# Edge network: both widened keep tiles in PSUM for 8 features at a time, two product tiles in turn

### Which function is being tuned?

```python
xs = concat([x[src, :8], x[dst, :8]])                    # 16 scalars
xv = concat([x[src, 8:], x[dst, 8:]]).reshape(E, 16, 3)  # 16 vectors
h  = sqrt(2) * relu(emb @ W1 / sqrt(10))                 # 16 gains
w  = (h @ W2 / 4).reshape(E, 7, 16, 8)                   # weights of each edge
...                                                      # einsums of xs, xv, directions with w
edge_ftr = concat([tanh(s_out), tanh(gates) * v_out]) * norm
return segment_sum(edge_ftr, dst, num_segments=N)        # 32 features
```

### What does the change do?

Both widened keeps become PSUM tiles for 8 features (one bank each) in place of SBUF tiles for 32. All four quarters of a scan read the same 8 rows. ScalarE widens to 8 features. To make room there are two product tiles in place of three. They are used in turn, so that the third product of a block uses the tile of its first, and TensorE's waits on `s_pr` follow: the second product tile of a block waits for one more product of VectorE than before, and so does the third.

```diff
         t3 = ph.sb("t3", [P, SG, 16, 3])
         hx = [ph.sb(f"hx{k}", [P, D, SG + 1]) for k in range(2)]
         rx = [ph.sb(f"rx{k}", [P, D, SG + 1]) for k in range(2)]
-        keep_h, keep_r = ph.sb("keep_h", [P, D, SG + 1]), ph.sb("keep_r", [P, D, SG + 1])
+        keep_h, keep_r = ph.ps("keep_h", [P, 8, SG + 1]), ph.ps("keep_r", [P, 8, SG + 1])
         fT = [ph.sb(f"fT{k}", [FW, BE]) for k in range(2)]
         hk = [ph.sb(f"hk{k}", [P, BE]) for k in range(2)]
         pr = [[ph.sb(f"pr{k}_{j}", [P, 2, BE]) for j in range(3)] for k in range(2)]
 ...
         o = [ph.sb(f"o{k}", [P, SG, NOUT]) for k in range(2)]
         u3 = ph.sb("u3", [P, SG, MOUT, 3])
         res = [ph.sb(f"res{k}", [P, SG, D]) for k in range(2)]
-        pp = [ph.ps(f"pp{k}", [P, 2, BE]) for k in range(3)]
+        pp = [ph.ps(f"pp{k}", [P, 2, BE]) for k in range(2)]
         px, py = ph.ps("px", [P, BE]), ph.ps("py", [P, BE])
         names = ("in", "hx", "xs", "rk", "rx", "cp", "emb", "dt", "F", "Fused", "of", "res", "out", "free")
         s_in, s_hx, s_xs, s_rk, s_rx, s_cp, s_emb, s_dt, s_F, s_Fu, s_of, s_res, s_out, s_free = ([ph.sem(f"{x}{k}") for k in range(2)] for x in names)
 ...
                     if n == 0:
                         v.wait_ge(s_hx[k], i + 1)
                         st.step(v.tensor_copy(hx[k][:, :, 0], hx[1 - k][:, :, SG]))
-                    st.did(v.tensor_tensor_scan(quarter(hx[k], n), quarter(keep_h, n), quarter(hx[k], n), 0.0, ALU.mult, ALU.add))
+                    st.did(v.tensor_tensor_scan(quarter(hx[k], n), quarter(keep_h, 0), quarter(hx[k], n), 0.0, ALU.mult, ALU.add))
                     if n == 3:
                         st.settle()
                         v.sem_inc(s_xs[k], 1)
 ...
                         v.wait_ge(s_h, q + 2)
                         v.wait_ge(s_S, q + 1)
                     v.wait_ge(s_P, 6 * q + 2 * j + 2)
-                    v.tensor_tensor(pr[x][j][:], pp[j][:], hk[x][:].unsqueeze(1).to_broadcast([P, 2, BE]), ALU.mult).then_inc(s_pr, 1)
+                    v.tensor_tensor(pr[x][j][:], pp[(x + j) % 2][:], hk[x][:].unsqueeze(1).to_broadcast([P, 2, BE]), ALU.mult).then_inc(s_pr, 1)
 
                 def outputs(i, k, part):
 
 ...
                         st.settle()
                         v.sem_inc(s_of[k], 1)
                         v.wait_ge(s_rk[k], i + 1)
-                    st.did(v.tensor_tensor_scan(quarter(rx[k], n), quarter(keep_r, n), quarter(rx[k], n), 0.0, ALU.mult, ALU.add))
+                    st.did(v.tensor_tensor_scan(quarter(rx[k], n), quarter(keep_r, 0), quarter(rx[k], n), 0.0, ALU.mult, ALU.add))
                     if n == 3:
                         st.settle()
                         v.sem_inc(s_rx[k], 1)
 ...
                             pe.sem_inc(s_Fu[k], 1)
                             transposes(*following(i, k), 0)
                         pe.wait_ge(s_fT, q + 2)
-                        pe.wait_ge(s_pr, 3 * q + 2)
                         for j in range(4):
-                            spread(x, pp[j // 2][:, j % 2, :], j, 0).then_inc(s_P, 1)
+                            if j % 2 == 0:
+                                pe.wait_ge(s_pr, 3 * q + j // 2 + 2)
+                            spread(x, pp[(x + j // 2) % 2][:, j % 2, :], j, 0).then_inc(s_P, 1)
                         if old:
                             back(q - 2)
-                        pe.wait_ge(s_pr, 3 * q + 3)
+                        pe.wait_ge(s_pr, 3 * q + 4)
                         for j in range(2):
-                            spread(x, pp[2][:, j, :], j, 1).then_inc(s_P, 1)
+                            spread(x, pp[x][:, j, :], j, 1).then_inc(s_P, 1)
                         if new:
                             pe.wait_ge(s_fT, q + 3)
                             gains(q + 1, 1 - x)
 ...
 
                 def wide_keep(out, t):
 
-                    return act.copy(out[:, :, 1:], O.keep[:, bass.ds(t * SG, SG)].unsqueeze(1).to_broadcast([P, D, SG]))
+                    return act.copy(out[:, :, 1:], O.keep[:, bass.ds(t * SG, SG)].unsqueeze(1).to_broadcast([P, 8, SG]))
 
                 def turn_rows(i, k):
```

### What did one profiled run look like?

How to read it: one execution, slowest core, us unless ns; L and a number is a source line. 1 busy time by engine, 2 the same in 40 slices (tenths; PEclk the granted TensorE clock), 3 DMA queues, 4 the chain that set the end, 5 groups by cost and what they waited for, 6 DMA issues and landing times. The chain is left out here.

```text
span 10836.3 us, 100198 instructions
## 1 busy us (share of the span) xinstructions
PE 4343.2 (40%) x23880; PEld 2587.4 (24%) x23880; DVE 6170.5 (57%) x15269; ACT 2784.5 (26%) x5786; POOL 7845.8 (72%) x7564
## 2 busy tenths in 40 slices
PE   3556773001333333300012999999981111111142
PEld 3445552000222222200011333333320111111121
DVE  8998883062555555528853999999972111111154
ACT  0001220040111111104741666666650000000043
POOL 5777777766777777766977777777757777777726
PEclk9999999999999999999999999999995555555575
DMA  6724442151222222233641222222211111111154
GB/s 215 234 27 98 109 111 56 18 201 37 67 64 67 63 67 63 68 134 146 237 158 28 39 40 40 40 40 40 40 30 28 37 34 37 37 34 37 37 190 137
DMA packets 801867, 862.30 MB, mean 80 GB/s; under 512 B 570870, under 2 KB 683391, under 8 KB 788637
## 3 DMA queue, kind: packets, MB, share of 16 engines
q1 hardware_dynamic: 519498, 467.41, 14.3%
q0 software_dynamic: 231360, 145.15, 7.9%
q10 hardware_dynamic: 50802, 247.85, 6.2%
HBM read 472.16 MB, written 399.63 MB: 80 GB/s over the span
## 5 line engine op out<-in xcount | busy, mean ns | idle before, releaser
L611 POOL DMA_INDIRECT net_g_st<-tab,net_g_ix x1568 | 1652.8, 1054 | 522.1 <-issue 498.4
L1084 POOL DMA_INDIRECT perm<-pm_buf,pm_ix x1568 | 1520.9, 970 | 526.9 <-issue 496.4
L611 POOL DMA_INDIRECT sort_g_st<-table_rows,sort_g_ix x1568 | 1490.5, 951 | 507.2 <-issue 504.0
L611 POOL DMA_INDIRECT z_g_st<-tabB,z_g_ix x1568 | 1481.6, 945 | 513.5 <-issue 499.9
L1324 DVE TENSOR_TENSOR net_pr<-net_pp,net_hk 128x1024 f32<-128x1024 f32 x1176 | 1411.4, 1213 | 190.1 <-PE net_pp L1430 119.8
L1721 DVE TENSOR_TENSOR_SCAN z_a<-keep_s,z_a 128x28 f32<-128x28 f32 x1760 | 317.9, 259 | 1602.7 <-DMA z_a<-fill_s 1602.4
L558 PE MATMUL pm_rk_look<-pm_rk_run_sb,pm_rk_oh_hi_t 98*128 98x128 f32 x1568 | 571.2, 488 | 1182.4 <-DVE pm_rk_before L515 1167.1
L1745 PE MATMUL z_pz<-ident,z_g_st 128*128 128x128 f32 x784 | 233.5, 397 | 1805.6 <-DMA z_g_st<-tabB,z_g_ix 1805.6
L1430 PE MATMUL net_pp<-net_fT,wall 32*128 32x512 f32 x4704 | 898.7, 644 | 28.4 <-DVE net_pr L1324 26.4
L1439 PE MATMUL net_py<-net_pr,sel 128*32 128x512 f32 x4704 | 765.2, 613 | 0.7 <-ACT net_o L1580 0.7
L558 PEld LDWEIGHTS pm_rk_look<-pm_rk_run_sb,pm_rk_oh_hi_t 98*128 98x128 f32 x1568 | 411.2, 323 | 1263.0 <-DVE pm_rk_before L515 1261.4
(11 more groups left out here) (450 smaller groups left out, 11724.9 us busy)
## 6 DMA issues: line engine op xcount, KB each, us to landing
rowsS<-ws_row SPq DMA_DIRECT2D x56, 1848.0 KB
fill_d<-sort_zero ACTq DMA_DIRECT2D x73, 784.0 KB
sort_rk_krow<-key_rows ACTq DMA_DIRECT2D x56, 896.0 KB
pm_rk_krow<-key_rows ACTq DMA_DIRECT2D x56, 896.0 KB
fill_s<-sort_zero ACTq DMA_DIRECT2D x38, 784.0 KB
unpack_in<-perm SPq DMA_DIRECT2D x8, 3724.0 KB
ws_in<-perm SPq DMA_DIRECT2D x56, 532.0 KB, 7.3
pm_in<-fill_d SPq DMA_DIRECT2D x56, 504.0 KB
```

The source lines that it names most:

```text
L611: g.indirect_dma_start(S.st[k][:, j, :], None, S.table, bass.IndirectOffsetOnAxis(ap=S.ix[k][:, j:j + 1], axis=0)).then_inc(S.s_rows[k], 16)
L1084: g.indirect_dma_start(out, bass.IndirectOffsetOnAxis(ap=ix[k][:, j:j + 1], axis=0), buf[k][:, j, :], None).then_inc(s_put[k], 16)
```

### How fast was the old version?

| | |
|---|---|
| time, median of 3 runs | 10833.33 us (10830.12 to 10834.07) |
| profiled execution, its time | 10837.97 us |
| its span | 10836.3 us |
| products of the edge network, first start to last start | 5917.9 to 8081.2 us, for 56 stages |
| in 7200 to 8100 us: busy PE, DVE, ACT, POOL | 846.39, 814.17, 574.57, 628.54 us |
| granted TensorE clock there | 0.98 of full |
| mean GpSimd instruction of a gather: edge network, last layer | 1054, 945 ns |
| idle time ahead of them, for 1568 | 522.1, 513.5 us |

### What was predicted before the run?

VectorE and TensorE were to be the limit, in a ring: 6 x 5.98 + 6.96 = 42.8 us a stage in place of 38.6, times 56, 237 us more. Predicted: 11065 us, between 10950 and 11125 in 8 cases of 10.

### Faster or slower?

Change in run time: +2.8%.

After the change the kernel takes 11140.25 us (median of 4 runs, 11128.43 to 11147.39), against 10831.73 us before (4 runs): a ratio of 1.0284, 95% interval 1.0268 to 1.0300. It is 308 us slower. The profiled execution took 11128.43 us against 10837.97, so 290 us are to be found in the traces; the other 18 us are spread between runs (the profiled run after lies 12 us under its median, the one before 6 us above).

A forecast was written before the change was run, and what follows sets the result against it.

The forecast's parts named there:

- GpSimd sets the pace before (38.6 us a stage): Edge network, kernel before: 28 gathers at 1.377 us, 38.6 us a stage, were said to set the pace of its 56 stages.
- PSUM keeps take the stretching off the gathers, 2 to 3 us a stage: GpSimd's gathers in the edge network: with the keeps in PSUM, most stretching under VectorE's scans goes, 2 to 3 us a stage.
- The third fill waits for the first product and closes a ring: TensorE's queue in the edge network: the third fill waits for the block's first product, closing a ring of 5.98 us a block.
- The block with the dot products takes 6.96 us and hides the ring: Edge network's block with the dot products: VectorE takes 6.96 us from first product to first product, which hides the ring.
- The sum, 5.98 us a block and 42.8 us a stage, 237 us in all: Edge network: 6 x 5.98 + 6.96 = 42.8 us a stage in place of 38.6, times 56 stages: 237 us more.
- The link from the third fill to the sums: Term of the ring in TensorE's queue: the sums come 1.07 us behind the third fill.
- The range: Whole kernel: a time between 10950 and 11125 us in 8 cases of 10, around the predicted 11065 us.

### Why the forecast of a slowdown held, and its size did not

The main cause is a wait. With two product tiles the third fill of a block goes into the tile of its first product, and so has to wait until VectorE has read it. TensorE works its queue in order; behind this fill stand the sums, the transposes and the fills for the next block, whose first product VectorE waits for in turn. That closes a ring of 6.05 us a block, in six of the seven blocks of a stage. With this wait alone put into the kernel before, which kept its three tiles and its SBUF keeps, the kernel took 11162.84 us, a ratio of 1.0305 (1.0285 to 1.0326); the whole change brought 1.0284 (1.0268 to 1.0300). With the keeps put back to SBUF and the two tiles left, it took 11134.47 us, as slow as with the keeps in PSUM.

The forecast was 11065 us, between 10950 and 11125; measured were 11140. Point by point:

- **GpSimd sets the pace before (38.6 us a stage).** Right. With two of its 28 gathers a stage left out, the kernel before became 80 us faster, and a stage took 37.1 us.
- **PSUM keeps take the stretching off the gathers, 2 to 3 us a stage.** Too large, though the number looks right. The mean fell from 1058 to 951 ns, and 28 x 0.107 is 3.0 us; but with two product tiles and the keeps in SBUF it was 988 ns, so the keeps themselves took off 28 x 0.037 = 1.0 us, and the rest came with the ring. The forecast had put all the long gathers, up to 1.36 us, down to VectorE's scans. In the trace before, VectorE's elementwise operations between SBUF tiles (for the dot products and the outputs) hold gathers up as well, which then take as long as 1.65 us, and the change leaves these tiles where they are. From 6200 to 7900 us, 1700 us or 44 stages, the gathers took 141 us more than 0.944 us each; 65 us of it fell on those that overlapped a scan, 1.5 us a stage, and 76 us on those that overlapped such an elementwise operation. The relief brought no time, as GpSimd now waits 317.9 of 1700 us.
- **The third fill waits for the first product and closes a ring.** Right; the links are those that the trace shows, one of them a little longer than was put down (below). When the transposes (0.59 us) were taken out of the ring by another order in TensorE's queue, it shrank to 5.46 us and the kernel to 10943.69 us, 196 us less, with the same two tiles.
- **The block with the dot products takes 6.96 us and hides the ring.** Right: 6.97.
- **The sum, 5.98 us a block and 42.8 us a stage, 237 us in all.** This step failed: it came out too small, at 237 us for 308. Two terms were off, one mis-sized and one put at nothing. The link from the third fill to the sums was taken from one block of the trace before as 1.07 us; it is 1.14 in nearly every block after, where the fill starts straight out of a wait (the gains matmul beside it starts 0.09 us after it and not 0.02), and 6 x 0.07 us x 56 is about 24 us. And the sum took every stage to be alike, while 14 of the 55 intervals from stage to stage were 1.65 us longer, as TensorE fell to half its clock in them (last section): another 23 us in the profiled run. The start and the end of the phase account for the 6 us or so that are left of its 290. The other 18 of the 308 are spread between runs: the profiled run was the fastest of the four after, 12 us under the median, and the one before 6 us above its median. How many stages ran at half clock in the runs without a profile is not known; with the same two tiles and the keeps in SBUF it was 28 of 55 in a run of 11151.03 us, so it may well be the 12 us.
- **The range.** Its upper end lay 60 us above the forecast and 15 us under the result, though the sum already stood on a ring without any slack, on which every small lateness counts 336 times. With the order of the queue as it was there was hardly anything to make the ring shorter and much to make it longer; the range should have reached further up than down. (The sum itself, 10833 + 237, gives 11070 us and not 11065.)

### What carries over to other kernels?

Before a buffer of a rotation is given away, write down the queue of the engine that fills it, and walk once around: product, wait, fill, and all that stands behind this fill in the same queue until the next product. If the way around is longer than the present pace, the buffer was not spare, however little the engines wait for it before. And ask first how far ahead of the next one the present limit is: here TensorE and VectorE stood only 1.5 us a stage behind GpSimd, so that no relief of GpSimd, however large, could have brought more than some 80 us. A number that comes out as forecast is not yet its cause either: the gathers became shorter by 3.0 us a stage, but only 1.0 us of it by the change that was meant to do it.

### What did the runs show of the hardware?

**An instruction of VectorE with two inputs in SBUF holds GpSimd up, one with an input in PSUM does not.** A scan and a gather in the kernel before:

```profile
7008.53 0.63 DVE L1299 TENSOR_TENSOR_SCAN net_hx<-net_keep_h,net_hx 128x232 f32<-128x232 f32 x1
7008.56 1.36 POOL L611 DMA_INDIRECT net_g_st<-tab,net_g_ix  x1 [0.31 <-issue]
```

And the kernel after:

```profile
7019.85 0.64 DVE L1299 TENSOR_TENSOR_SCAN net_hx<-net_keep_h,net_hx 128x232 f32<-128x232 f32 x1
...
7019.92 0.94 POOL L611 DMA_INDIRECT net_g_st<-tab,net_g_ix  x1 [0.30 <-issue]
```

The scan itself takes as long from PSUM (631 ns on average, 639 before). Of the gathers that started under a scan, between 5950 and 8050 us, 223 of 287 took over 1.05 us before, and none of 236 after. Scans are not the only ones. A multiplication of the dot products, between SBUF tiles, in the kernel before:

```profile
7023.64 0.90 DVE L1311 TENSOR_TENSOR net_t<-net_F,nv 128x672 f32<-128x672 f32 x1
7023.84 1.51 POOL L611 DMA_INDIRECT net_g_st<-tab,net_g_ix  x1 [0.30 <-issue]
```

Of the gathers that started under one of the elementwise operations between SBUF tiles at lines 1311, 1337, 1340 and 1352, 227 of 233 took over 1.05 us, up to 1.65; of the 730 that started under a product of the edge network, which reads PSUM, none did.

The Trainium skill says in "SBUF — State Buffer", section "SBUF: two separate sides", that VectorE and GpSimd share a pair of SBUF ports under an exclusive lock, and that a VectorE instruction with two SBUF inputs contends for it with a GpSimd instruction that reads SBUF. The trace agrees in kind, with 1.36 against 0.94 us. New was the way it repeats. A gather that is held up starts its successor later by as much, so that three in a row (7008.56, 7010.22, 7011.88) fell into step with VectorE's scans, 1.66 us apart, and each was held up again.

**TensorE can fall to half its clock for a few microseconds after a wait of 1.66 us.** In the kernel before with nothing but the later wait ahead of the third fill, one block (TensorE's timeline), and the windows around its sums:

```profile
7014.50 0.70 PE L1430 MATMUL net_pp<-net_fT,wall 32*128 32x512 f32 x2 [1.66 <-DVE net_pr L1324]
...
7015.69 3.50 PE L1439 MATMUL net_py<-net_pr,sel 128*32 128x512 f32 x12
```

```profile
7010.00:7015.60 5.60, 3.94 (x26) 1.53 (x22) 5.21 (x6) 2.01 (x6) 4.14 (x5) 0.99 0.26 91
7015.60:7019.10 3.50, 3.50 (x15) 0.57 (x12) 2.48 (x4) 1.89 (x3) 2.59 (x4) 0.52 0.10 14
7019.20:7023.00 3.80, 3.05 (x22) 1.46 (x22) 2.08 (x3) 1.65 (x5) 2.89 (x4) 1.00 0.07 13
```

The granted clock (the third number from the end) is 0.52 while the sums run, half of full, so 1.2 in place of 2.4 GHz, and they take 3.50 us in place of 1.91. Just before, TensorE had stood idle for 1.66 us behind the dot products. A stage in which this happens is 1.65 us longer. It struck 35 of 55 stages in that run and 14 of 55 after the change, where TensorE's wait at this place was 1.36 us; 21 x 1.65 is 35 us, and the two profiled runs are 31 us apart, so these stages account for the late wait alone coming out above the whole change. It struck none of 55 in the kernel with two tiles and the transposes behind the first fills, where the wait was 0.92 us. But with two tiles and the keeps in SBUF, where the wait was again 1.36 us, it struck 28 of 55, in a run of 11151.03 us. So the length of this wait alone doesn't set how often the clock falls, and what else does is open. The kernel before shows the same fall after a longer wait:

```profile
7287.30 1.07 PE L1445 MATMUL net_py<-ident,net_oT 128*128 128x128 f32 x4 [4.21 <-ACT net_oT L1567]
```

```profile
7288.00:7290.00 2.00, 2.00 (x8) 0.51 (x6) 0.00 (x0) 0.47 (x3) 1.61 (x2) 0.50 0.11 16
```

The Trainium skill, in "TensorE: Matmul & The Clock Gate", section "Part 1: The HAM clock gate (the "warmup" mystery)", says that the array's clock is gated by how busy TensorE has been. These rows agree in kind: the granted clock is 0.52 behind an idle time of 1.66 us and 0.50 behind one of 4.21 us.
